# Two attention stages: a running state moved into its loop, and a bias multiplied in after the exponential

## What was changed

In layer 0 the block that sums the states of all chunks into an array is removed; one state is kept, and the adds and copies that advance it stand inside the chunk loop. In layer 1 the matmul that adds the bias (identity times bias) is removed: the bias table is exponentiated once per head, and each step multiplies the exponentiated scores by it on VectorE. The two heads of a pair are taken one after the other, with the scores in two alternating halves of psA; the sums use banks 0 and 1 of psB, the reciprocal's broadcast bank 2, and K, V and V's transposes bank 3. Preparation and attention are written as generators; `drive` takes three pieces of a pair's attention to one piece of the next pair's preparation, and then the rest of whichever is left. kTp, vnat and the weights have two buffers.

```diff
@@ l0_attn
-            for ch in range(1, NCH):
-                P.op("vector", lambda eng, ch=ch: eng.tensor_add(
-                    kv32.ap((0, 64)), kv32.ap((0, 64)),
-                    kvch_sb.ap((0, 64))[:, (ch - 1) * 128:ch * 128]),
-                     reads=[kvch_sb.keys, kv32.keys], writes=[kv32.keys], tag=f"pf_kva{hp}_{ch}")
...
-                P.op("scalar", lambda eng, ch=ch, kvst=kvst: eng.copy(
-                    kvst[:, ch * 128:(ch + 1) * 128], kv32.ap((0, 64))),
-                     reads=[kv32.keys], writes=[kpn_sb.keys], tag=f"pf_pv{hp}_{ch}")
...
@@ inside the chunk loop, after the matmuls of the chunk
+                if ch < NCH - 1:
+                    P.op("vector", lambda eng, ch=ch: eng.tensor_add(
+                        kv32.ap((0, 64)), kv32.ap((0, 64)),
+                        kvch_sb.ap((0, 64))[:, ch * 128:(ch + 1) * 128]),
+                         reads=[kvch_sb.keys, kv32.keys], writes=[kv32.keys], tag=f"pf_kva{hp}_{ch}")
...
+                    P.op("scalar", lambda eng: eng.copy(kvbf.ap((0, 64)), kv32.ap((0, 64))),
+                         reads=[kv32.keys], writes=[kvbf.keys], tag=f"pf_kvb{hp}_{ch}")
...
@@ l1_attn
+        expstk = [ar.sv(1984, BF16), ar.sv(1984, BF16)]
+        kTp = [ar.sv(T // 2, BF16), ar.sv(T // 2, BF16)]
+        vnat0 = ar.sv(1088, BF16)
+        vstg = ar.sv(512)
+        ab0 = ar.sv(512, BF16)
+        vnat = [vnat0, ar.sv(1088, BF16)]
+        attn_bf = [ab0, ar.sv(512, BF16)]
...
+        def prep_gen(hp):
...
+            for half in range(4):
+                c0 = half * 512
+                for ci in range(NCT):
+                    P.op("tensor", lambda eng, pi=pi, ci=ci, c0=c0: eng.matmul(
+                        psB[:, 1536:2048], wtile(wk[pi])[:, ci, :],
+                        xnT[:, ci, c0:c0 + 512], start=(ci == 0), stop=(ci == NCT - 1)),
+                         reads=[wk[pi].keys, xnT], writes=[pk(psB, [3])],
+                         tag=f"l1a_k{hp}_{half}_{ci}")
+                    yield
+                P.op("scalar", lambda eng, pi=pi, hp=hp, c0=c0: eng.activation(
+                    kTp[pi].ap()[:, c0:c0 + 512], psB[:, 1536:2048], AF.Identity,
+                    bias=bseg.ap()[:, 8 + hp:9 + hp]),
+                     reads=[pk(psB, [3]), bseg.keys], writes=[kTp[pi].keys],
+                     tag=f"l1a_ke{hp}_{half}")
+                yield
...
+                for tj in range(4):
+                    ti = half * 4 + tj
+                    P.op("tensor", lambda eng, tj=tj: eng.transpose(
+                        psB[:, 1536:1664], vstg.ap()[:, tj * 128:(tj + 1) * 128], ident_f32[:]),
+                         reads=[vstg.keys, ident_f32], writes=[pk(psB, [3])],
+                         tag=f"l1a_vt{hp}_{ti}")
+                    yield
...
+        def attn_gen(hp):
...
+                P.dma("gpsimd", out=est.ap()[:, 0:NF], in_=Hd["rel_stack"].ap()[h],
                       reads=[Hd["rel_stack"]], writes=[est.keys], tag=f"l1a_stk{h}")
+                P.op("scalar", lambda eng, est=est: eng.activation(
+                    est.ap()[:, 0:NF], est.ap()[:, 0:NF], AF.Exp),
+                     reads=[est.keys], writes=[est.keys], tag=f"l1a_estk{h}")
+                yield
+            for h2 in range(2):
...
+                for qh in range(2):
+                    q0 = qh * 1024
+                    for kc in range(NCH):
+                        sb0 = (kc % 2) * 1024
+                        ab = attn_bf[kc % 2]
+                        for tb in range(2):
+                            P.op("tensor", lambda eng, kc=kc, sb0=sb0, tb=tb, r0=r0, r1=r1, q0=q0, hp=hp, pi=pi: eng.matmul(
+                                psA[:, sb0 + tb * 512: sb0 + (tb + 1) * 512],
+                                kTp[pi].ap()[r0:r1, kc * 128:(kc + 1) * 128],
+                                big0[r0:r1, hp, q0 + tb * 512: q0 + (tb + 1) * 512],
+                                start=True, stop=True),
...
+                        P.op("scalar", lambda eng, ab=ab, sb0=sb0: eng.activation(
+                            ab.ap(), psA[:, sb0:sb0 + 1024], AF.Exp),
...
+                        P.op("vector", lambda eng, ab=ab, est=est, f0=f0: eng.tensor_mul(
+                            ab.ap(), ab.ap(), est.ap()[:, f0:f0 + 1024]),
+                             reads=[ab.keys, est.keys], writes=[ab.keys],
+                             tag=f"l1a_bm{h}_{qh}_{kc}")
                         for tb in range(2):
-                            P.op("tensor", lambda eng, sp0=sp0, tb=tb, est=est, f0=f0: eng.matmul(
-                                psA[:, sp0 + tb * 512: sp0 + (tb + 1) * 512],
-                                ident_bf[:], est.ap()[:, f0 + tb * 512: f0 + (tb + 1) * 512],
-                                start=False, stop=True),
...
+                            P.op("tensor", lambda eng, ab=ab, kc=kc, tb=tb, h2=h2, vnat_r=vnat_r, pi=pi: eng.matmul(
+                                psB[0:68, tb * 512:(tb + 1) * 512],
                                 vnat_r[:, kc, h2 * 68:(h2 + 1) * 68],
                                 ab.ap()[:, tb * 512:(tb + 1) * 512],
                                 start=(kc == 0), stop=(kc == NCH - 1)),
...
+                        yield
...
+        def drive(agen, pgen, ratio=3):
+            done_a = agen is None
+            done_p = pgen is None
+            while not (done_a and done_p):
+                for _ in range(ratio):
+                    if not done_a:
+                        try:
+                            next(agen)
+                        except StopIteration:
+                            done_a = True
+                if not done_p:
+                    try:
+                        next(pgen)
+                    except StopIteration:
+                        done_p = True
+
+        drive(None, prep_gen(0))
+        for hp in range(NP):
+            drive(attn_gen(hp), prep_gen(hp + 1) if hp + 1 < NP else None)
```

More of the change, by code:

```diff
@@ L661, in l0_attn @@
                  reads=[pk(psA, [3])], writes=[kst_sb.keys], tag=f"pf_kse{hp}")
-            kvst = kpn_sb.ap((0, 64))
-            kstst = kststates.ap((0, 64))
             P.op("vector", lambda eng: eng.memset(kv32.ap((0, 64)), 0.0),
                  reads=[], writes=[kv32.keys], tag=f"l0a_kv0{hp}")
-            P.op("vector", lambda eng: eng.memset(kst32.ap((0, 64))[:, 0:2], 0.0),
+            P.op("vector", lambda eng: eng.memset(kst32.ap((0, 64)), 0.0),
                  reads=[], writes=[kst32.keys], tag=f"l0a_ks0{hp}")
[L668 to L671, removed]
-            for ch in range(1, NCH):
-                P.op("vector", lambda eng, ch=ch: eng.tensor_add(
-                    kv32.ap((0, 64)), kv32.ap((0, 64)),
-                    kvch_sb.ap((0, 64))[:, (ch - 1) * 128:ch * 128]),
-                     reads=[kvch_sb.keys, kv32.keys], writes=[kv32.keys], tag=f"pf_kva{hp}_{ch}")
[L677 to L680, removed]
-                P.op("scalar", lambda eng, ch=ch, kvst=kvst: eng.copy(
-                    kvst[:, ch * 128:(ch + 1) * 128], kv32.ap((0, 64))),
-                     reads=[kv32.keys], writes=[kpn_sb.keys], tag=f"pf_pv{hp}_{ch}")
-                P.op("scalar", lambda eng, ch=ch, kstst=kstst: eng.copy(
-                    kstst[:, ch * 2:(ch + 1) * 2], kst32.ap((0, 64))[:, 0:2]),
-                     reads=[kst32.keys], writes=[kststates.keys], tag=f"pf_ps{hp}_{ch}")
+            P.op("scalar", lambda eng: eng.copy(kvbf.ap((0, 64)), kv32.ap((0, 64))),
+                 reads=[kv32.keys], writes=[kvbf.keys], tag=f"l0a_kvb0{hp}")
+            P.op("scalar", lambda eng: eng.copy(kstbf.ap((0, 64))[:, 0:2], kst32.ap((0, 64))[:, 0:2]),
+                 reads=[kst32.keys], writes=[kstbf.keys], tag=f"l0a_ksb0{hp}")
             for ch in range(NCH):
@@ L721, in l0_attn @@
                          tag=f"pf_ni{hp}_{ch}_{h2}")
+                if ch < NCH - 1:
[3 more added lines that the diff above has]
+                         reads=[kvch_sb.keys, kv32.keys], writes=[kv32.keys], tag=f"pf_kva{hp}_{ch}")
+                    P.op("vector", lambda eng, ch=ch: eng.tensor_add(
+                        kst32.ap((0, 64))[:, 0:2], kst32.ap((0, 64))[:, 0:2],
+                        kst_sb.ap((0, 64))[:, ch * 2:(ch + 1) * 2]),
+                         reads=[kst_sb.keys, kst32.keys], writes=[kst32.keys], tag=f"pf_ksa{hp}_{ch}")
+                    P.op("scalar", lambda eng: eng.copy(kvbf.ap((0, 64)), kv32.ap((0, 64))),
+                         reads=[kv32.keys], writes=[kvbf.keys], tag=f"pf_kvb{hp}_{ch}")
+                    P.op("scalar", lambda eng: eng.copy(kstbf_r[:, 0:2], kst32.ap((0, 64))[:, 0:2]),
+                         reads=[kst32.keys], writes=[kstbf.keys], tag=f"pf_ksb{hp}_{ch}")
                 nrv = nr_sb.ap((0, 1))[:, pb * 256:pb * 256 + 256]
@@ L794, in l1_attn @@
     def l1_attn(ar):
[L795 to L797 removed]
         expstk = [ar.sv(1984, BF16), ar.sv(1984, BF16)]
[L799 removed]
```

(135 more changed lines are left out.)

33 lines of the change are left out of this document (9 added, 24 removed).

## What the kernel has to compute

```python
# layer 0, per head (16 heads, D = M = 64), over chunks of 128 rows
def step(carry, inp):
    kv_state, k_state = carry
    qp = relu(q_ch @ proj); kp = relu(k_ch @ proj)
    ctx_hist = qp @ kv_state;  norm_hist = qp @ k_state
    aw = (qp @ kp.T) * mask
    out = (ctx_hist + aw @ v_ch) / (norm_hist + aw.sum(-1) + DELTA)
    return (kv_state + kp.T @ v_ch, k_state + kp.sum(rows)), out

# layer 1, per head (16 heads, dk = 64)
scores = q @ k.T / sqrt(dk)
bias = rel_emb[:, pos[:, None] - pos[None, :] + (L - 1)]
out = softmax(scores + bias) @ v
```

## Where the time went without the edit

| what | value |
|---|---|
| time, median of 2 runs | 6433.46 us (6417.39 to 6449.53) |
| the profiled execution's own time | 6416.3 us |
| its span, slowest core | 6414.8 us (cores 6358.8 to 6414.8) |
| TensorE matmul busy | 4111.0 us (64%) |
| VectorE busy | 1614.1 us (25%) |
| ScalarE busy | 1042.8 us (16%) |
| chain that ended last | PE 55%, DVE 17%, DMA 9%, ACT 9%, issue 7% |
| one head pair of layer 0 attention, 802.0 to 955.6 | 153.6 us, matmul busy 78.2, granted clock 0.58 |
| one head pair's attention in layer 1, 2121.6 to 2413.5 | 291.9 us, matmul busy 220.2, granted clock 0.53 |
| from there to the next pair's steady steps, 2413.5 to 2459.5 | 46.0 us, matmul busy 23.0, granted clock 0.69 |

### Its profile

How to read it: one execution, slowest core, us unless ns; L and a number is a source line. 1 busy time by engine, 2 the same in 40 slices (tenths; PEclk the granted TensorE clock), 3 DMA queues, 4 the chain that set the end, 5 groups by cost and what they waited for, 6 DMA issues and landing times.

```text
span 6414.8 us, 46121 instructions; the slowest of 8 cores (6358.8 to 6414.8 us)
## 1 busy us (share of the span) xinstructions
PE 4111.0 (64%) x12905; PEld 1359.8 (21%) x13106; DVE 1614.1 (25%) x2399; ACT 1042.8 (16%) x1018; POOL 160.1 (2%) x204
## 2 busy tenths in 40 slices
PE   6434555555465777777878787777256666776758
PEld 2111222222111211111111111111122222232323
DVE  3764444444404011211111111212201011111103
ACT  1011111111110222222222222222010101111110
POOL 0000000000000000000000000000000000000000
PEclk9665555555587655555555555555678777777877
DMA  2010000000001101011010101000111122021112
GB/s 58 5 10 6 6 6 7 7 7 1 5 9 11 23 0 16 0 16 16 0 16 0 16 0 16 0 13 5 11 18 19 20 23 33 7 33 14 27 20 66
DMA packets 178849, 91.52 MB, mean 14 GB/s; under 512 B 135188, under 2 KB 168340, under 8 KB 178580
## 3 DMA queue, kind: packets, MB, share of 16 engines
q0 software_dynamic: 158080, 70.99, 9.0%
q1 hardware_dynamic: 15586, 17.14, 0.9%
q10 hardware_dynamic: 4932, 0.43, 0.1%
HBM read 150.85 MB, written 8.67 MB: 25 GB/s over the span
## 4 chain that ended last, share of the span: by engine, by line
PE 55%; DVE 17%; DMA 9%; ACT 9%; issue 7%; DVEq 1%; POOLq 0%; ACTq 0%; POOL 0%; SPq 0%
PE psA L897 9%; PE psA L904 8%; PE psB L923 4%; PE psB L1228 4%; ACT scratch L914 4%; PE psA L1221 4%; DVE scratch L727 3%; DVE scratch L936 3%; PE psA L1255 2%; PE psA L571 2%; PE psA L1157 2%; PE psB L1255 2%; PE psB L1163 2%; DMA scratch<-rel_stack 2%; DMA scratch<-up_w 1%
## 5 line engine op out<-in xcount | busy, mean ns | idle before, releaser
L914 ACT ACTIVATE scratch<-psA 128x1024 bf16<-128x1024 f32 x512 | 524.3, 1024 | 1502.9 <-PE psA L904 1434.2
L897 PE MATMUL psA<-big,scratch 64*128 64x512 bf16 x1024 | 619.1, 605 | 47.7 <-DMA scratch<-rel_stack 25.1
L936 DVE RECIPROCAL scratch<-psB 1x1024 bf16<-1x1024 f32 x32 | 209.7, 6552 | 1745.9 <-PE psB L923 1744.3
L904 PE MATMUL psA<-scratch,c_idb 128*128 128x512 bf16 x962 | 586.5, 610 | 94.1 <-DMA scratch<-rel_stack 94.1
L923 PE MATMUL psB<-scratch 128*68 128x512 bf16 x1024 | 536.5, 627 | 112.7 <-ACT scratch L914 107.4
L1221 PE MATMUL psA<-xnT,scratch 128*128 128x512 bf16 x989 | 419.1, 424 | 133.7 <-DMA scratch<-gate_w 79.4
L1228 PE MATMUL psB<-xnT,scratch 128*128 128x512 bf16 x1017 | 429.7, 423 | 64.6 <-DMA scratch<-up_w 46.8
L1157 PE MATMUL psA<-xnT,scratch 128*128 128x512 bf16 x512 | 216.6, 423 | 262.5 <-DMA scratch<-sgwT 255.9
L729 PE MATMUL psB<-scratch,c_onb 1*64 1x256 bf16 x128 | 49.4, 386 | 484.2 <-DVE scratch L727 484.2
L1239 DVE TENSOR_TENSOR scratch<-scratch 128x2048 bf16<-128x2048 bf16 x32 | 39.2, 1225 | 801.9 <-ACT scratch L1237 801.9
L904 PEld LDWEIGHTS psA<-scratch,c_idb 128*128 128x128 bf16 x1024 | 108.5, 106 | 566.0 <-issue 566.0
(11 more groups left out here) (241 smaller groups left out, 4141.7 us busy)
## 6 DMA issues: line engine op xcount, KB each, us to landing
scratch<-rel_stack POOLq DMA_DIRECT2D x16, 992.0 KB, 11.2
scratch<-x SPq DMA_DIRECT2D x16, 512.0 KB, 4.1
scratch<-gate_w POOLq DMA_DIRECT2D x16, 512.0 KB, 6.0
scratch<-up_w POOLq DMA_DIRECT2D x16, 512.0 KB, 7.7
scratch<-down_w POOLq DMA_DIRECT2D x16, 512.0 KB, 13.3
y<-scratch SPq DMA_DIRECT2D x16, 512.0 KB, 2.6
scratch<-WqkvT POOLq DMA_DIRECT2D x24, 256.0 KB, 4.4
scratch<-sgwT POOLq DMA_DIRECT2D x16, 256.0 KB, 4.4
```

Of the source, the lines that this page charges most:

```text
L897: P.op("tensor", lambda eng, kc=kc, sp0=sp0, tb=tb, r0=r0, r1=r1, q0=q0, hp=hp: eng.matmul(psA[:, sp0 + tb * 512: sp0 + (tb + 1) * 512], k ...
L904: P.op("tensor", lambda eng, sp0=sp0, tb=tb, est=est, f0=f0: eng.matmul(psA[:, sp0 + tb * 512: sp0 + (tb + 1) * 512], ident_bf[:], est.ap( ...
L914: P.op("scalar", lambda eng, ab=ab, sp0=sp0: eng.activation(ab.ap(), psA[:, sp0:sp0 + 1024], AF.Exp), reads=[pk(psA, [sp0 // 512, sp0 // 5 ...
L936: P.op("vector", lp(lambda eng, av0=av0, nrbf=nrbf: eng.reciprocal(nrbf, psB[64:65, av0:av0 + 1024])), reads=[pk(psB, [av0 // 512, av0 // ...
```

## On the chip

The kernel now needs 10.3% more time.

| | before | after |
|---|---|---|
| time, median | 6402.95 us (10 runs, 6384.65 to 6474.93) | 7056.76 us (11 runs, 7035.28 to 7102.19) |
| ratio, 95% interval | | 1.1025 [1.099, 1.106] |
| span of the profiled execution | 6414.8 us | 7042.0 us |
| TensorE matmul busy | 4111.0 us (64%) | 3621.3 us (51%) |
| VectorE busy | 1614.1 us | 1972.9 us |

The account below looks back on a forecast made before the run. Two attention stages were taken to wait on chains between engines, not on one busy engine. 6433 - 144 + 410 + 150 = 6849 us, taken as 6840, range 6690 to 6960.

Parts of the forecast that it names:

- +410: Second attention: each head becomes a serial chain, 8.2 us for both against 6.62; 256 x 1.6 = +410 us.
- The saving in layer 0: First attention: state adds moved into the chunk loop run while VectorE would wait for TensorE; 8 x 18.0 = -144 us.
- the same page rule: Bias buffers share a 512-word page, so the second load waits for the first's exponential; the 15.41 us wait remains.
- about 80 of them: K/V preparation is hardly hidden: about 80 of its 107 pieces still run after the attention of the pair.
- about +15 us per pair: K/V preparation left after the attention goes through one PSUM bank, each eviction in the chain: about +15 us per pair.
- 8 x 19 = +150 us: K/V preparation at about +15 us per pair plus 4 us for two new bias exponentials, together +150 us.
- 0.62: New product on VectorE in a second-attention step: half the size of one of 1.23 us, so about 0.62.
- The way to the other side: TensorE granted 2.4 instead of 1.2 GHz: step matmuls halve, 510 us, ending near 6330 us; given little chance.

## Afterwards

### Why the prediction was right in its direction and wrong in its size

**The main cause, seen rightly.** The change takes the heads of a pair one after the other and removes the second head's matmuls from under the first head's exponential. TensorE takes the step's score matmuls, then stands until exponential and product are done, then takes the value matmuls: 4.12 us per head in a row, 8.24 for a pair where it was 6.62. Over 256 pairs of steps that is +415 of the 627 us, the main cause of the loss; I had put down +410. The proof is an experiment that changes only TensorE's order: with the next step's score matmuls ahead of this step's value matmuls the stage of the pairs fell from 2990.6 to 2091.5 us, below the 2334.7 us of the kernel before, with all of the product's 355 us on VectorE still there. And with the product taken out and the old bias matmuls back, in the changed order, a step rose to 4.47 us and the kernel to a median of 7216.43 us (at best 7145.2, where the changed kernel's best was 7035.28). The changed kernel did alternate two halves of PSUM for the scores; it bought nothing, since no instruction used the second half early. The Trainium skill says in TensorE: Matmul & The Clock Gate, Step-by-step: what each phase is for, that matmuls stay in program order and only weight loads are pulled ahead. The trace agrees: no score matmul passed a value matmul that waited, 512 times and 1188.6 us in all.

**The saving in layer 0, wrong.** Before, the running state was summed ahead of the chunk loop, 18.0 us per pair in the chain. I held that its adds and copies would be hidden in the chunk loop, "8 x 18.0 = -144 us". The eight pairs together gave 48 us. That the adds and copies would be hidden is one of the two steps that failed. The state, its bf16 copy and the start of the row of normalizers lie in one 512-word page of `scratch`, so the normalizer's add waited for ScalarE's copies (102.2 us in all), and a chunk took 5.83 us in place of 5.04: 8 x 15 x 0.79 = 95 us given back. I had read the slack of VectorE and not the addresses. With the state, its copy and the normalizers on pages of their own, a chunk took 4.65 us and the stage 1093.6 in place of 1227.5 us. I had applied the same page rule to the bias buffers of layer 1, and not here.

**The preparation, priced behind the steps and not among them.** This is the other step that failed. A preparation is 107 pieces (single matmuls, evictions, loads), of which one follows every three steps of the attention. The prediction held that about 80 of them still run behind the attention, that the single bank costs "about +15 us per pair", and that with the bias tables 8 x 19 = +150 us are added. What lies outside the bare steps grew by 241 us. What the prediction priced, it priced well: behind the steps of the first pair K and V took 43.6 us in place of 29.2, and from there it was 19.7 us to the next exponential in place of 18.6. But the sum has no term for the other pieces, which stand among the steps, and none for the normalization of the softmax. Each piece stands between this step's value matmuls and the next step's scores and costs its full time: a pair that carries pieces took 299.7 us from its first exponential to its last, the one that carries none 291.9, which is 55 us for seven pairs. The normalization, now once per head, costs 20.2 us for two heads in the run with the old preparation put back, where both together took 18.2, which is 32 us over 16 of them. That leaves 241 - 55 - 32 = 154 us, an estimate, against the 150 predicted. Putting the old preparation back, alone, took 293 us off, 36.7 per pair, but there the load of the bias tables also came free of V's copies, which it waited for in the kernel before. The Trainium skill advises in Perfetto Trace Analysis, Matmuls, to rotate independent groups of matmuls through different PSUM banks so that one is emptied while the next is made. The runs here agree, as far as they go: the put-back preparation, four banks at a time, is the shorter one, though it differs in more than the banks: its matmuls stand in unbroken rows and its bias load starts earlier.

**The sum.** The terms missed by 96 us in layer 0 and 96 us in layer 1's pairs (655.9 against 410 + 150). Another 19 us came in the other stages, for which the prediction had nothing; 11.4 of them are the first pair's K and V weights, whose load waited for the last query projection. The terms of the prediction add up to 416, and 416 + 96 + 96 + 19 = 627, the difference of the spans. That the step came out within 5 us over the kernel (415 against 410) is no luck, as its terms were measured one by one (the product 0.69 us, where the prediction had 0.62). That what runs behind the steps came out so near is in part luck, as no row stood behind its +15 us.

**The way to the other side** was a granted clock of 2.4 GHz in the lighter stage. It didn't come: 0.51 after, 0.53 before. TensorE waited more than before, in every step.

### What to carry to other kernels

When two independent streams are taken apart so that an operation can be dropped, price the step as a chain again: on an engine that runs in program order, a second buffer is worth nothing until the next tile's instructions stand ahead of this tile's wait. Work moved "into the gaps" has to stand where the engine would wait, here between scores and value matmuls. Behind the wait it cost its full time. No run here put the preparation at the better place; for the next step's scores the experiment shows it. Before counting a small operation as hidden, look up which addresses or keys the dependence tracking joins it with.

### What the runs showed that I hadn't expected

Placing the small buffers of layer 0 anew made a chunk faster than it had been before the change (4.65 against 5.04 us), so the kernel before probably paid for shared pages too (no run placed its buffers anew), and 31 us more came back in a projection whose weights had shared pages with neighbours. With the scores one step ahead the changed kernel was faster than the one before (6137.92 against at best 6385.95 us), though every other step of the odd pairs still waited on a shared page.
